# Time steps as a logarithm in the decays of a state-space mixer, and an expert loop over four tiles with weights loaded in parts

**Trace summary.** The page is one execution under the profiler, slowest core; times in us unless marked ns, Lnnn a source line. Parts: engine busy times, 40 slices in busy tenths (PEclk is TensorE's granted clock), DMA queues, the critical chain, the costliest instruction groups (busy, mean ns, idle before and its releaser), DMA issues. The chain is left out here.

```text
span 1883.4 us, 35995 instructions
## 1 busy us (share of the span) xinstructions
PE 1640.7 (87%) x9680; PEld 1362.7 (72%) x9681; DVE 1355.9 (72%) x3074; ACT 791.1 (42%) x1645; POOL 757.6 (40%) x845
## 2 busy tenths in 40 slices
PE   3789999999863899999897599999994899999897
PEld 3678778778753677777775488888883677777775
DVE  6379999999968566666665577777768666666665
ACT  2378888888840222222232344544430222222221
POOL 2233654644610455555475212212110455555554
PEclk9999999999975999999999799999995899999999
DMA  4000343443445444443532303100002244444532
GB/s 148 28 1 23 116 137 125 153 139 124 154 140 204 130 115 112 111 112 64 141 70 37 123 24 100 37 30 28 23 29 104 36 112 116 112 112 90 136 49 39
DMA packets 118270, 173.53 MB, mean 92 GB/s; under 512 B 19632, under 2 KB 73136, under 8 KB 117840
## 3 DMA queue, kind: packets, MB, share of 16 engines
q1 hardware_dynamic: 90816, 134.76, 20.9%
q0 software_dynamic: 27408, 38.22, 12.4%
HBM read 111.73 MB, written 61.21 MB: 92 GB/s over the span
## 5 line engine op out<-in xcount | busy, mean ns | idle before, releaser
L751 ACT ACTIVATE HIDDEN_HI<-BK 128x512 fp32r<-128x512 f32 x142 | 85.1, 599 | 567.4 <-PE BK L718 567.4
L708 PE MATMUL BK<-RING,TOKENS_HI 128*128 x568 | 240.6, 424 | 8.0 <-issue 4.2
L705 PE MATMUL BK<-RING,TOKENS_HI 128*128 x568 | 246.4, 434 | 0.0
L711 PE MATMUL BK<-RING,TOKENS_LO 128*128 x568 | 228.2, 402 | 0.0
L243 PE MATMUL BK<-RING,HIDDEN_HI 128*128 x568 | 171.8, 303 | 3.8 <-DVE HIDDEN_LO L829 3.1
L671 POOL COPY IDC<-IDX 128x1 int32 (+1 forms) x142 | 103.9, 732 | 150.0 <-DVEq L146 130.9
L673 POOL DMA_INDIRECT KEEP<-xn_dram,IDC x142 | 143.7, 1012 | 41.1 <-POOL IDC L671 41.1
L244 PE MATMUL BK<-RING,HIDDEN_HI 128*128 x568 | 159.9, 281 | 0.0
L1090 DVE SCALAR_TENSOR_TENSOR PHASE<-PHASE 128x256 f32<-128x256 f32 x288 | 138.3, 542 | 29.2 <-ACT PHASE L1446 29.2
L245 PE MATMUL BK<-RING,HIDDEN_LO 128*128 x568 | 158.5, 279 | 0.0
L708 PEld LDWEIGHTS BK<-RING,TOKENS_HI 128*128 128x128 f32 x568 | 109.0, 192 | 55.6 <-issue 41.4
(11 more groups left out here) (304 smaller groups left out, 4866.6 us busy)
## 6 DMA issues: line engine op xcount, KB each, us to landing
RING<-w_split SPq DMA_DIRECT2D x16, 3072.0 KB, 12.4
X<-in_w SPq DMA_DIRECT2D x24, 512.0 KB, 3.6
w_split<-SPLIT_HI SPq DMA_DIRECT2D x24, 512.0 KB, 3.5
w_split<-SPLIT_LO SPq DMA_DIRECT2D x24, 512.0 KB, 4.5
X<-in_b SPq DMA_DIRECT2D x2, 4096.0 KB, 17.4
X<-in_u SPq DMA_DIRECT2D x2, 2048.0 KB, 12.4
X<-in_u SPq DMA_DIRECT2D x16, 256.0 KB, 2.9
acc_dram<-KEEP SPq DMA_DIRECT2D x16, 256.0 KB, 3.2
```

The costliest lines, as they stand in the source:

```text
L705: eng.matmul(out, XFH[:, p, x], hi, start=k == 0, stop=False)
L708: eng.matmul(out, XFH[:, p, x], lo, start=False, stop=False)
L711: i = eng.matmul(out, XFL[:, p, x], hi, start=False, stop=k == KD - 1)
```

**Starting point.**

| | before |
|---|---|
| median of 3 runs (lowest, highest) | 1888.59 us (1887.05, 1891.28) |
| profiled execution: time, span | 1885.14 us, 1883.4 us |
| TensorE, weight loads, busy | 1640.7 us (87%), 1362.7 us (72%) |
| VectorE, ScalarE, GpSimd, busy | 1355.9 us (72%), 791.1 us (42%), 757.6 us (40%) |
| granted clock of TensorE, mean | 0.948 of full speed |

**Computes.**

```python
# mixer (per batch row, time step and head h of 8; 64 channels per head, state of 128)
dt = softplus(dt + dt_bias); A = -exp(A_log)
state = state * exp(dt * A) + (dt * x)[..., None] * B[..., None, :]
y = einsum('bhpn,bn->bhp', state, C) + D * x
y = y * silu(z); y = rmsnorm(y) * norm_w; x = x + y @ W_out.T

# expert layer, twice (4096 tokens, K = 2 of N = 8 experts)
val, idx = top_k(softmax(x @ Wr.T + br) ...); val = val / val.sum(-1)
h = x @ Wl1[n] + bl1[n]; a, b = h[:, :512], h[:, 512:]
y[n] = (silu(a) * b) @ Wl2[n] + bl2[n]
out = sum over the K chosen n of val * y[n]
```

**Modification.** In the mixer `dt` no longer multiplies `x`. Its logarithm (of `max(dt, 2e-38)`, one ScalarE instruction on 128x256 before the loop) is added to the exponent's bias `PNC`, so the decay matrices carry the factor, and TensorE takes `XS` itself. `PWD`, the decay to the end of a chunk, gets the factor in the same way. In the expert layers TensorE's queue loads four tiles' expert numbers into four registers at once, every fourth tile, and its loop covers four tiles in one pass. An expert's weights are loaded in six parts of 512 KB; from the third expert of a layer on, each part is awaited before the next one starts.

```diff
-        def ring_load(sp, n):
-            sp.dma_start(in_parts(RING[:, n % 2].bitcast(f32)), w_split[n % E].rearrange("j p n -> p j n")).then_inc(ring_loaded[n % 2], 16)
+        RING_PARTS = 6
+        def ring_load(sp, n, paced=False):
+            to, src = in_parts(RING[:, n % 2].bitcast(f32)), w_split[n % E].rearrange("j p n -> p j n")
+            for i in range(RING_PARTS):
+                x = slice(2 * i, 2 * i + 2)
+                sp.dma_start(to[:, x], src[:, x]).then_inc(ring_loaded[n % 2], 16)
+                if paced:
+                    sp.wait_ge(ring_loaded[n % 2], 16 * (n // 2 * RING_PARTS + i + 1))
...
-                ring_load(sp, f * E + e)
+                ring_load(sp, f * E + e, paced=True)
                 ring_here(sp, f * E + e)
...
+            def fetch_four(t):
+                eng.load(four, EXPERT[0:1, ds(t, 4)])
-            def next_slot(p):
+            def next_slot(p, at):
+                coming = four[at]
                 eng.reg_alu(raised, coming, E * f + 1, ALU.add)
...
-            def body(h, parts=(0, 1)):
+            def body(h, parts=(0, 1), odd=None):
+                odd = h % 2 if odd is None else odd
                 for p in parts:
                     t = 2 * h + p
-                    o = 1 - p
+                    o, at = 1 - p, (2 * odd + p + 2) % 4
                     if eng_name == "pe":
                         parts = {}
                         if there(t + 2):
-                            parts[0] = lambda: fetch_expert(t + 2)
-                            parts[2] = lambda: next_slot(p)
+                            if at == 0:
+                                parts[0] = lambda: fetch_four(t + 2)
+                            parts[2] = lambda: next_slot(p, at)
...
-            with eng.Fori(1, looped) as h:
-                body(h)
+            if eng_name == "pe":
+                with eng.Fori(0, (looped - 1) // 2) as g:
+                    body(2 * g + 1, odd=1)
+                    body(2 * g + 2, odd=0)
+            else:
+                with eng.Fori(1, looped) as h:
+                    body(h, odd=0)
...
+            dve.tensor_scalar(x, PDT, LEAST, None, ALU.max).then_inc(M["ln_in"], 1)
...
-            st(dve.tensor_scalar(PNC, BK[3][:, 0:256], -1.0, None, ALU.mult))
+            dve.wait_ge(M["ln_out"], 1)
+            st(dve.scalar_tensor_tensor(PNC, BK[3][:, 0:256], -1.0, x, ALU.mult, ALU.add))
...
-            dve.wait_ge(M["act_out"], 2)
-            st(dve.tensor_tensor(PWD, PWD, PDT, ALU.mult))
...
-            def xdt(c, b):
-                q = 2 * c + b
-                dve.wait_ge(M["xs"], q + 1)
-                need(dve, M["y1"], q - 1)
-                dve.tensor_tensor(XDT[:, b].rearrange("p (h n) -> p h n", h=H),
-                                  XS[:, b].rearrange("p (h n) -> p h n", h=H),
-                                  spread(PDT[:, ds(q * 8, 8)], HD), ALU.mult).then_inc(M["xdt"], 1)
...
                     mask(c, 0)
-                    xdt(c, 0)
                     from_state(c, 0)
-                    xdt(c, 1)
                     increment(c, 0)
...
+            act.wait_ge(M["ln_in"], 1)
+            act.activation(SP_[0], SP_[0], ACT.Ln).then_inc(M["ln_out"], 1)
...
-                need(act, M["xdt"], q - 1)
+                need(act, M["y1"], q - 1)
...
-                pe.wait_ge(M["xdt"], q + 1)
+                pe.wait_ge(M["xs"], q + 1)
                 for h in range(H):
-                    i = pe.matmul(BK[1][:, h * HD:(h + 1) * HD], LM[:, b, h, :], XDT[:, b, h * HD:(h + 1) * HD],
+                    i = pe.matmul(BK[1][:, h * HD:(h + 1) * HD], LM[:, b, h, :], XS[:, b, h * HD:(h + 1) * HD],
```

More of the change, by code:

```diff
@@ L34 @@
 MASKED = -1.0e30
+LEAST = 2.0e-38
 RSQRT_BITS = float(0x5f3759df)
@@ L380, in hybrid_block @@
             "decay", "masked", "y2", "st", "y1", "y2_read", "y1_read", "st_read", "y", "scaled", "ytr", "yth", "yt", "po", "po_out",
-            "xtr", "xs", "xdt", "xdec", "dx", "square", "ln", "sum", "xn", "xn_tr", "xn_t", "logits", "logits_out",
+            "xtr", "xs", "ln_in", "ln_out", "xdec", "dx", "square", "ln", "sum", "xn", "xn_tr", "xn_t", "logits", "logits_out",
             "sum_stored", "rows_stored", "x_here", "w_hi", "w_lo")}
@@ L541, in route_dve @@
             st.clear()
-        def ring_load(sp, n):
-            sp.dma_start(in_parts(RING[:, n % 2].bitcast(f32)), w_split[n % E].rearrange("j p n -> p j n")).then_inc(ring_loaded[n % 2], 16)
+        RING_PARTS = 6
[6 more added lines that the diff above has]
+                    sp.wait_ge(ring_loaded[n % 2], 16 * (n // 2 * RING_PARTS + i + 1))
         def ring_here(sp, n):
-            sp.wait_ge(ring_loaded[n % 2], 16 * (n // 2 + 1))
+            sp.wait_ge(ring_loaded[n % 2], 16 * (n // 2 + 1) * RING_PARTS)
             sp.sem_inc(weights_here, 1)
@@ L640, in experts @@
             gath, scat = (r["gath0"], r["gath1"]), (r["scat0"], r["scat1"])
-            if eng_name in ("pe", "dve"):
+            if eng_name == "dve":
                 coming = eng.alloc_register(f"{eng_name}_coming_{f}")
@@ L646, in experts @@
             if eng_name == "pe":
+                four = [eng.alloc_register(f"tile_expert{i}_{f}") for i in range(4)]
                 up_slot, down_slot = ([eng.alloc_register(f"{n}_slot{p}_{f}") for p in range(2)] for n in ("up", "down"))
@@ L834, in experts @@
             if eng_name == "pe":
-                fetch_expert(0)
+                fetch_four(0)
                 pe_transpose(0, 0, 0)
                 pe_transpose(1, 0, 1)
-                next_slot(0)
+                next_slot(0, 0)
                 pe_ready(0)
-                pe_up(0, 0, 0, {0: lambda: fetch_expert(1)})
-                pe_up(0, 0, 1, {1: lambda: eng.reg_mov(down_slot[0], up_slot[0]), 2: lambda: next_slot(1)})
+                pe_up(0, 0, 0)
+                pe_up(0, 0, 1, {1: lambda: eng.reg_mov(down_slot[0], up_slot[0]), 2: lambda: next_slot(1, 1)})
                 pe_ready(1)
@@ L867, in experts @@
             splits = f == 0 and eng_name in ("act", "pool")
-            looped = SLOTS_T // 2 - (1 + 6 * splits)
+            looped = SLOTS_T // 2 - (2 if eng_name == "pe" else 1 + 6 * splits)
             body(0)
-            with eng.Fori(1, looped) as h:
-                body(h)
+            if eng_name == "pe":
[5 more added lines that the diff above has]
+                    body(h, odd=0)
             for h in range(looped, SLOTS_T // 2):
```

**Predicted.** The prediction took VectorE to set the mixer's pace and TensorE's own sequencer to lose time in the expert loops, beside waits for gathered rows. 1888.6 - 20 - 25 - 15 = 1829 us, between 1800 and 1866 us.

**Outcome.** Run time went down by 1.6%.

The kernel takes 1856.94 us (median of 4 runs, 1856.1 to 1860.91) against 1888.0 us before: a ratio of 0.9837, 95% interval 0.9818 to 0.9855, so 27 to 34 us faster. The span of the profiled execution went from 1883.4 to 1855.8 us.

| stretch of the span, us | before | after | difference |
|---|---|---|---|
| start to first expert matmul (mixer, routing) | 617.2 | 608.2 | -9.0 |
| first expert loop | 401.5 | 389.4 | -12.1 |
| attention, second routing | 451.6 | 451.9 | +0.3 |
| second expert loop | 396.1 | 389.1 | -7.0 |
| end | 17.0 | 17.2 | +0.2 |

What follows compares the result with a forecast made beforehand.

Steps and rivals of the forecast that it cites:

- 20 us in the mixer: Mixer: 32 multiplications of 0.927 us leave VectorE, about 30 us, of which 20 us were counted as gain.
- 25 us from fetching the expert numbers of four tiles into registers at once: Expert loops: three of four fetches go in 142 tiles, 106 times 0.24 us, 25 us saved.
- 15 us from loading weights in parts: Expert loops: six-part loads let gathers in between; 15 us counted of some 28 us of TensorE's waits for rows.
- the usual gap: Fetch in the expert loops: some 0.08 us taken off the mean stop of 0.32 us, leaving 0.24 us.
- strongest way to the other side: Paced parts take 30 us, six short experts wait ten us each, mixer and fetch save little: about 1,910 us; slower 0.07.

**Why the prediction was right in direction and twice too large.**

The forecast was 1829 us, with 1800 to 1866 us as the range; 1857 us were measured, inside the range, with half of the forecast gain. The kernel became 1.6% faster, which is less than the 2% from which a kernel counts as faster here, so the outcome is of the kind "the same", to which the forecast gave 0.05. It named three gains, 20 us in the mixer, 25 us from fetching the expert numbers of four tiles into registers at once, 15 us from loading weights in parts. Put in one after the other they measure about 7 us (the mixer's part alone), 11 to 13 us (the loop over four tiles, loads whole) and 9 to 13 us (the loads in parts), each pair from the ratios and from the times; by the ratios they add up to the 31 us of the whole.

The main cause of the measured gain lies in the two expert loops, which became 19.1 us shorter (797.6 to 778.5 us): TensorE was busy there 25.5 us less (757.0 to 731.5 us), since its weight-load queue stood still at the fetch for 12.4 us in place of 41.4, and idle 6.4 us more (40.6 to 47.0 us), since it waited longer for gathered rows. The stages before the first expert matmul gave 9.0 us.

**The stops at the fetch were sized rightly, in part by luck, and half of them was paid back.** The forecast took 25 us for three of four fetches; the queue's stand fell by 26.5 us where only the loop had changed and the loads were whole. Of the 29 us by which it fell in the whole change, 18 are the fetch's: with a fetch in each tile again, in the loop over four tiles, the queue stood 30.4 us. The other 11 us went with the longer loop, which the sum did not have. (The 0.08 us that the forecast took off for the usual gap are nearer 0.05 us in the trace.) What failed is the step from the queue to the time. A tile that is 0.2 us shorter leaves its gathered rows 0.2 us less to arrive, and rows that come beside a weight load were already late. With the mixer's part alone the waits for rows were 47.5 us; with the four-tile loop added they were 53.0 us, and TensorE's granted clock fell to 0.50, the lower of its two levels, ten times in place of six, each time for 3.4 us and at a cost of at most 1.7 us. So 13 us of the time remained. The reverse agrees: with a fetch in each tile again the queue stood 18 us longer and the kernel took about the same time, 1857.9 against 1856.9 us, as it waited 6.8 us less for rows and its clock did not fall at all in the loops.

**The parts helped, by another way than the one forecast.** The prediction let gathers in between the parts and took 15 us off the waits. The waits rose instead, from 46.4 to 54.2 us for the whole change, and were 53.0 us with whole loads: one long wait behind each load became two or three short ones. Of the gathers whose landing the traces tell (106 of 142 in each kernel), 9 of the 26 beside a whole load landed after 6.1 to 6.6 us and the other 17 after 2.8 to 2.9, those beside a part after 4.4 us in the median, and those without a load after 2.8 us. The gain came from TensorE's clock. Behind a wait of 2.87 us it fell to 0.50 for 3.4 us; with whole loads this happened ten times in the expert loops, with parts five times. TensorE was busy in these loops for 740.0 us with whole loads and for 731.5 us with parts, 8.5 us less, beside the 8.9 us between the two kernels. The Trainium skill, TensorE: Matmul & The Clock Gate, section "HAM oscillation — how this bites in real kernels", describes this pattern, a wait for a DMA between bursts of matmuls after which the next burst starts at half rate. The trace agrees, with shorter waits than most of those that the section shows. Gathers beside a load landed later, by the 2.8 against 4.4 to 6.6 us above. The Trainium skill, DMA: Bandwidth & Descriptors, section "Issuing engines are not separate DMA queues", says that transfers run on the same DMA engines and interleave, whichever engine starts them. The later landings fit this; no run here shows that this sharing is the way in which a load delays a gather.

**The loads cost more than the prediction saw.** Without the weight loads from the third expert of each layer on, whose weights that kernel leaves out, the kernel took 1818.6 us, 38 us less, and the waits for rows fell from 54.2 to 21.4 us. The parts have taken 9 to 13 us of what the loads cost; 38 us are still there. The forecast's strongest way to the other side, that short experts wait ten us each for weights in paced parts, did not come: a load in parts took 24 to 26 us in place of 12.4, but TensorE waited for weights once, 2.3 us.

**The mixer's term failed at VectorE's share of busy time.** The prediction read VectorE's 243.68 of 260 us as the limit and took 20 of the 30 us of removed work. The same row has TensorE at 245.07 us, so it does not single out VectorE. With that part alone the gain was 7 us in the runs and 8.4 us in the trace. In the kernel after, 36.4 us of multiplications are gone and the taps of the convolution are 13.6 us shorter, but 20.1 us came back as a wait for GpSimd's scaling of the state, 9.1 us as a wait for ScalarE and 10.5 us as a longer addition of `D * x`, which leaves 10.3 us. Moving three taps ahead of the wait for GpSimd removed nearly all of it and saved nothing (1857.3 us): the taps themselves became 19.6 us longer. So part of VectorE's busy time is time in which it is held up, and a removed instruction frees that time for the next one to be held up in. That GpSimd holds it up is read from the traces, where the taps took 468 to 489 ns whenever GpSimd was idle and up to 1495 ns beside it; no run took GpSimd's work away. Which chain then sets the mixer's pace stays open; giving GpSimd the scaling first made the kernel 10 us slower.

**What to carry to other kernels.**

An engine's short stops in an inner loop can be sized well from the queue's waits, but the gain is what is left after the next-latest input of that loop: read how much earlier than needed that input lands before counting the whole. When a large transfer delays small ones that a tile waits for, cutting it up can pay even if the sum of the waits stays the same: here 53.0 us of waits with ten falls of TensorE's clock became 54.2 us with five. A busy share near 94% on VectorE is not a bound while its durations lie far above their minima (0.678 us at least, 0.927 us in the median and 1.137 us on average for the multiplication that was removed); look first at what else was at work in the long ones.

**What the runs showed of the hardware that was not expected.**

VectorE's instructions with both inputs in SBUF got longer where GpSimd was at work, and those that read PSUM did not. From the timeline after, in which GpSimd splits weights from 306.29 us on:

```profile
306.29 5.45 POOL L1782 TENSOR_TENSOR SPLIT_LO<-X,SPLIT_HI 128x512 fp32r<-128x512 f32 x4
306.38 0.67 DVE L1151 TENSOR_TENSOR PHASE<-PHASE,BK 128x512 f32<-128x512 f32 x1
...
308.79 1.81 DVE L1157 TENSOR_TENSOR PHASE<-PHASE 128x512 f32<-128x512 f32 x1
```

The one that reads a PSUM bank (`BK`) took 0.67 us, the one with both inputs in SBUF 1.81 us for the same 128x512 elements. It is so throughout the mixer of this kernel: line 1151, with an input in PSUM, took 671 to 690 ns in the 28 cases beside GpSimd and 671 to 678 ns in the four without; line 1157, with both in SBUF, took 1028 to 1825 ns in its 28 cases beside GpSimd and 675 to 681 ns in the four without. The Trainium skill, SBUF — State Buffer, section "SBUF: two separate sides", states the rule: a VectorE instruction with two SBUF inputs and a GpSimd instruction that reads SBUF take turns at a shared port pair, each for a whole instruction. The rows agree with it.

Falls of TensorE's clock in the expert loops came with waits for gathered rows, but not with each of them. With the loads whole, ten of twelve waits of 2.4 to 3.9 us had 3.4 us at half rate at their end or right behind; in the kernel before, six of twelve waits of 2.1 to 2.9 us. With the loads in parts it was so for waits of 1.79 to 2.49 us, as the one of 1.85 us that ends at 687.34 us, while one of 1.88 us in the same kernel, and those of up to 1.90 us with a fetch in each tile, passed without one. So the length of the wait alone does not tell whether the clock falls.
